# Moved divisions, a later first AV product, narrower waits and a split last row block in an attention and FP4 MLP layer

**Profile.** How to read it: one execution, slowest core, us unless ns; L and a number is a source line. 1 busy time by engine, 2 the same in 40 slices (tenths; PEclk the granted TensorE clock), 3 DMA queues, 4 the chain that set the end, 5 groups by cost and what they waited for, 6 DMA issues and landing times.

```text
span 1367.6 us, 18907 instructions; the slowest of 8 cores (1347.0 to 1367.6 us)
## 1 busy us (share of the span) xinstructions
PE 1187.2 (87%) x5856; PEld 461.5 (34%) x5856; DVE 1054.5 (77%) x1408; ACT 687.9 (50%) x803; POOL 194.9 (14%) x387
## 2 busy tenths in 40 slices
PE   3888898989888888888887779789999999999993
PEld 1322233323222222222222223244444444444441
DVE  2697888878878888787788448679987888888871
ACT  1076777868777878777778622312122221222212
POOL 2001111111111111111111123300011101111001
PEclk9999999999999999999999899989999999999997
DMA  9564545444354553645545836983333433324321
GB/s 145 108 152 106 123 105 120 121 104 130 81 118 107 111 138 104 140 112 147 139 130 132 216 119 213 325 253 83 86 86 83 115 83 86 86 76 107 83 63 57
DMA packets 179317, 167.33 MB, mean 122 GB/s; under 512 B 141842, under 2 KB 141842, under 8 KB 178324
## 3 DMA queue, kind: packets, MB, share of 16 engines
q1 hardware_dynamic: 164132, 127.97, 35.9%
q0 software_dynamic: 15088, 38.16, 11.8%
HBM read 111.30 MB, written 34.34 MB: 106 GB/s over the span
## 4 chain that ended last, share of the span: by engine, by line
PE 41%; DVE 26%; issue 13%; DMA 12%; ACT 4%; POOL 2%; DVEq 1%; POOLq 0%; ACTq 0%; SPq 0%
PE ps L1033 14%; PE ps L590 9%; PE ps L1102 6%; PE ps L470 5%; PE ps L426 4%; DVE AV L613 3%; DMA den_scr<-AV 3%; DMA cD<-den_scr 3%; PE ps L421 2%; DMA recD<-rec_scr 2%; DMA rec_scr<-cR 2%; DVE fr L234 2%; DVE attnT L636 2%; DVE SD L521 2%; DVE wst L239 2%
## 5 line engine op out<-in xcount | busy, mean ns | idle before, releaser
L562 ACT ACTIVATE PT<-ps,tab 128x1024 bf16<-128x1024 f32 x384 | 407.0, 1121 | 132.5 <-PE ps L470 130.7
L590 PE MATMUL ps<-PT,V 128*128 128x512 bf16 (+1 forms) x1280 | 318.6, 354 | 63.5 <-DVE AV L613 59.8
L470 PE MATMUL ps<-Q,KT 64*128 64x512 bf16 (+1 forms) x1280 | 210.5, 352 | 41.6 <-DVE SD L521 32.0
L1033 PE MATMUL ps<-wuT,x1qT 128*128 128x512 bf16 (+1 forms) x768 | 169.0, 363 | 10.6 <-DVE hb L1048 10.6
L426 PE MATMUL ps<-xTs,wqk 128*128 128x512 bf16 x512 | 149.7, 402 | 30.4 <-DMA xTs<-xT 17.2
L1033 PE MATMUL ps<-wgT,x1qT 128*128 128x512 bf16 (+1 forms) x768 | 168.0, 362 | 2.3 <-ACT sg L1043 2.1
L590 PEld LDWEIGHTS ps<-PT,V 128*128 128x128 bf16 x1280 | 91.3, 99 | 227.9 <-issue 214.2
L1102 PE MATMUL ps<-wdT,hqT 128*128 128x512 bf16 x704 | 154.6, 379 | 2.7 <-DMA hqT<-hq 2.7
L470 PEld LDWEIGHTS ps<-Q,KT 64*128 64x128 bf16 x1280 | 50.8, 94 | 234.0 <-issue 233.7
L859 ACT ACTIVATE junk<-ring 128x1024 bf16<-128x1024 f32 x16 | 16.9, 1057 | 197.2 <-DVE ring L1110 197.2
L1043 ACT ACTIVATE sg<-ps 128x512 f32<-128x512 f32 (+1 forms) x96 | 51.2, 553 | 127.7 <-PE ps L1033 110.1
(11 more groups left out here) (80 smaller groups left out, 1220.8 us busy)
## 6 DMA issues: line engine op xcount, KB each, us to landing
ring<-x_scr SPq DMA_DIRECT2D x32, 512.0 KB, 5.2
wst<-wg SPq DMA_DIRECT2D x22, 512.0 KB, 4.4
wst<-wu SPq DMA_DIRECT2D x22, 512.0 KB, 4.2
wst<-wd SPq DMA_DIRECT2D x16, 704.0 KB, 4.6
recD<-rec_scr POOLq DMA_DIRECT2D x64, 128.0 KB, 3.5
out<-ring POOLq DMA_DIRECT2D x16, 512.0 KB, 6.4
wg_scr<-wtr SPq DMA_DIRECT2D x22, 256.0 KB, 4.4
wu_scr<-wtr SPq DMA_DIRECT2D x22, 256.0 KB, 5.0
```

Of the source, the lines that this page charges most:

```text
L470: return op(TE, a, lambda e: e.matmul(out=out, lhsT=KT[hp % 2][r0:r0 + 64, kt * 128:(kt + 1) * 128], rhs=QR[u % 3][n][r0:r0 + 64, q0:q1], ...
L562: f = op(AC, k0, lambda e: e.activation(out=PT[ri], in_=src, func=AF.Exp, scale=scl), need)
L590: tok = op(TE, ka, lambda e, h=h, k=k, c0=c0, q0=q0, w=w: e.matmul(out=ps_ab[h][:, q0:q0 + w], lhsT=VV[g][:, k, hp % 4, 8 * h:8 * h + 128] ...
L1033: tk = fop(TE, t0, lambda e, i=i, wT=wT, pst=pst: e.matmul(out=pst[g][:, 0:F], lhsT=x1qT[tt % 2][:, i, :], rhs=wT[:, n0:n0 + nn, i, :], st ...
```

**Old kernel.**

- time, median of 3: 1366.99 us
- the profiled execution: its time / span of the slowest core: 1369.19 / 1367.6 us
- spans of the 8 cores: 1347.0 to 1367.6 us
- TensorE matmul busy: 1187.2 us (87%)
- VectorE busy: 1054.5 us (77%)
- ScalarE busy: 687.9 us (50%)
- GpSimd busy: 194.9 us (14%)

**Task.**

```python
def attn(x, ...):                       # 16 heads of 64, T = 2048, D = 1024
    q, k, v = x @ Wq.T + bq, x @ Wk.T + bk, x @ Wv.T + bv
    scores = einsum('bqhd,bkhd->bhqk', q, k) * hd ** -0.5
    scores = scores * exp(-alpha * abs(i - j))
    return softmax(scores) @ v @ Wo.T + bo
def fp4_linear(x, w):                   # both rounded to FP4 in blocks of 16
    return einsum('bsk,nk->bsn', fp4_quant_dequant(x), fp4_quant_dequant(w))
def ffn(x, ...):                        # inner width 2816
    h = silu(fp4_linear(x, w_gate)) * fp4_linear(x, w_up)
    return fp4_linear(h, w_down)
x = layernorm(x + attn(x, ...))
x = layernorm(x + ffn(x, ...))
```

**Modification.** Five edits. The first AV product of a unit has its place 2.6 steps behind its exp instead of 1.5. The reciprocal is 8 steps behind the unit's last AV product instead of 5.5 (19 for the last unit), and the division 18 instead of 14 (33 instead of 23 for the last unit), which is behind the next unit's two copies. The MLP's buffers hb, hq and hqT, which lie over the row buffers of Wo, wait for the stores of those row buffers that they overlap, each at its first use, instead of hb for all of them. The down products wait for the second transposed half only at the 12th of 22 steps. The last row block computes its two column halves one after the other and norms them by halves: statistics on VectorE, scaling of one half on ScalarE and of the other on VectorE, and two stores from two queues.

```diff
-            ka = max([k0 + (1.5 if first else 0.5), av_at[0] + 0.02]
+            ka = max([k0 + (2.6 if first else 0.5), av_at[0] + 0.02]
@@ put_norm
-            t3 = dv(ka + 5.5, 0.15, lambda e: e.reciprocal(out=cR, in_=cD), [t2, rec_st[0]])
+            kr = ka + 8.0 if u < NU - 1 else ka + 19.0
+            t3 = dv(kr, 0.15, lambda e: e.reciprocal(out=cR, in_=cD), [t2, rec_st[0]])
             recip[0] = t3
-            t4 = op(PO, ka + 5.6, lambda e: e.dma_start(
+            t4 = op(PO, kr + 0.1, lambda e: e.dma_start(
                 out=rec_d[s].rearrange("(p j) -> p j", j=8), in_=cR), [t3], sem=d_n3, k=16)
...
-                t5 = op(PO, ka + 5.7, lambda e, half=half: e.dma_start(
+                t5 = op(PO, kr + 0.2, lambda e, half=half: e.dma_start(
...
-            km = ka + 14.0 if u < NU - 1 else ka + 14.0 + 9.0
+            km = ka + 18.0 if u < NU - 1 else ka + 33.0
@@ MLP, waits
+        HB_WAS = ((), (0,), (0, 1))
+        HQ_WAS = ((1, 2), (2,))
+        HQT_WAS = ((3, 4), (4,))
...
-            old = [ch_.toks[4]] if ch_ is not None else gate + list(w_free.values())
+            old = [ch_.toks[4]] if ch_ is not None else gate + [w_free[i] for i in HB_WAS[hs]]
...
+                    was = [w_free[i] for i in HQT_WAS[tt % 2]] if tt < 2 else []
...
-                        [tok, fr_], sem=d_ht[half][tt % 2], k=16)
+                        [tok, fr_] + was, sem=d_ht[half][tt % 2], k=16)
...
-                      lambda: [hq_tr.get(idx - 2)], lambda: [], lambda: []]
+                      lambda: [hq_tr.get(idx - 2)] + (
+                          [w_free[i] for i in HQ_WAS[q]] if idx < 2 else []),
+                      lambda: [], lambda: []]
@@ job_d
+            final = tt == NTT - 1
+            order = [(it, c) for it in range(NIT) for c in range(2)]
+            if final:
+                order = [(it, c) for c in range(2) for it in range(NIT)]
+            tks = []
+            for it, c in order:
+                need = []
+                if (it, c) == (0, 0):
+                    need = [hq_tr[2 * tt], y_free[y][0]] + t_wd
+                elif (it, c) == (NIT // 2, 0):
+                    need = [hq_tr[2 * tt + 1]]
...
+            if final:
+                last_rows(row, ya, tks, ld, t0)
+                return
...
+        def last_rows(row, ya, tks, ld, t0):
+
+            hv = lambda a, h: a[:, 512 * h:512 * h + 512]
+            c = lambda i, j=1: stat2[:, i:i + j]
+            st = []
+            for h in range(2):
+                rt, t = urgent(t0 + 22 * SLOT * (h + 1), 0.63, lambda e, h=h: e.tensor_tensor(
+                    out=hv(row, h), in0=hv(ya, h), in1=hv(row, h), op=ALU.add), [tks[h], ld])
+                tk, t = urgent(t, 0.75, lambda e, h=h: e.bn_stats(
+                    out=c(6 * h, 6), in_=hv(row, h)), [rt])
+                st.append(tk)
...
+            n0 = fop(AC, t + 0.05, lambda e: e.activation(
+                out=hv(row, 0), in_=hv(row, 0), func=AF.Identity, scale=c(14), bias=c(15)), [tk])
+            n1, _ = urgent(t + 0.05, 0.6, lambda e: e.tensor_scalar(
+                out=hv(row, 1), in0=hv(row, 1), scalar1=c(14), scalar2=c(15),
+                op0=ALU.mult, op1=ALU.add), [tk])
+            for h, n in enumerate((n0, n1)):
+                fop((PO, SP)[h], t + 1.0, lambda e, h=h: e.dma_start(
+                    out=hv(out_r[NTT - 1], h), in_=hv(row, h)), [n], sem=d_fin[h], k=16)
```

More of the change, by code:

```diff
@@ L800, in build_program @@
         d_xt = sems("dXT", 2)
+        d_fin = sems("dFin", 2)
         d_ht = [sems("dHTa", 2), sems("dHTb", 2)]
@@ L1098, in job_d @@
             t0 = max(pe[0], y_free[y][1] + 0.01, a + 0.1)
[L1099 to L1107, removed]
+            final = tt == NTT - 1
[9 more added lines that the diff above has]
+                    need = [hq_tr[2 * tt + 1]]
+                last = it == NIT - 1 and (c == 1 or final)
+                tk = fop(TE, t0, lambda e, it=it, c=c: e.matmul(
+                    out=ya[:, c * 512:(c + 1) * 512], lhsT=hqT[tt % 2][:, it, :],
+                    rhs=wdT[:, 4 * c:4 * c + 4, it, :],
+                    start=(it == 0), stop=(it == NIT - 1)), need, signal=last)
+                if last:
+                    tks.append(tk)
             pe[0] = t0 + 44 * SLOT
             d_last[tt] = tk
+            if final:
+                last_rows(row, ya, tks, ld, t0)
+                return
             rt, t = urgent(pe[0] + 0.05, 1.25, lambda e: e.tensor_tensor(
@@ L1117, in job_d @@
             out_last[s] = sv
+        def last_rows(row, ya, tks, ld, t0):
[8 more added lines that the diff above has]
+                st.append(tk)
+            tk, t = urgent(t, 0.21, lambda e: e.bn_aggr(out=c(12, 2), in_=c(0, 12)), st)
+            tk, t = urgent(t, 0.15, lambda e: e.tensor_scalar(
+                out=c(0), in0=c(12), scalar1=-1.0, scalar2=None, op0=ALU.mult), [tk])
+            tk, t = urgent(t, 0.15, lambda e: e.tensor_scalar(
+                out=c(1), in0=c(13), scalar1=EPS, scalar2=None, op0=ALU.add), [tk])
+            tk = fop(PO, t + 0.05, lambda e: e.tensor_tensor(
+                out=c(14), in0=c(1), in1=nhalf, op=ALU.pow), [tk])
+            tk = fop(PO, t + 0.06, lambda e: e.tensor_tensor(
+                out=c(15), in0=c(0), in1=c(14), op=ALU.mult), [tk])
+            t += 1.0
+            n0 = fop(AC, t + 0.05, lambda e: e.activation(
[6 more added lines that the diff above has]
+                    out=hv(out_r[NTT - 1], h), in_=hv(row, h)), [n], sem=d_fin[h], k=16)
         for tt in range(NTT):
@@ L1148, in build_program @@
             op(SP, END, lambda e, r=r: e.wait_ge(d_rs[r].h, d_rs[r].n), [], signal=False)
+        for f in d_fin:
+            op(SP, END, lambda e, f=f: e.wait_ge(f.h, f.n), [], signal=False)
         p.finish()
```

**Forecast.** The prediction took attention to bound the kernel first, TensorE and VectorE waiting for each other once per unit. Its terms, 32 + 6 + 10 + 5 = 53 us, shaded to 49, gave 1318 us, between 1298 and 1342.

**Effect.** New time over old: 0.9603, so faster.

The changed kernel takes 1312.38 us (median of 4, 1309.72 to 1316.91) against 1367.37 us for the kernel before (1366.61 at the fastest). The ratio is 0.9603, 95% interval 0.9569 to 0.9637: faster by 55 us. In some executions the cores of one die or both show a lower granted clock and take some per cent longer (here one of the kernel before, 1444.18 us); ratios and comparisons leave them out.

The account below looks back on a forecast made before the run.

Parts of the forecast that it names:

- attention, to the last AV product: Attention: later reciprocal, division and first AV product cut TensorE's and VectorE's waits; 32 us counted of 128.
- Wo's head: Start of Wo: the last unit's reciprocal no longer holds VectorE 5.6 us before the first row is added; 6 us.
- Wo's end: Wo to MLP: the first MLP product no longer waits 11.79 us for the last x1 store; 10 us.
- tail: Last row block: halves on two engines, 7.8 to about 4.5 us, 3.5 counted; down products beginning on first transposed half, 1.5.
- clock: Whole kernel: granted clock in attention already 0.94 to 0.97, busier TensorE may lose some; savings shaded from 53 to 49 us.
- the prediction's own contrary case: Attention held by VectorE's queue, delayed products only move the stall; 21 us won elsewhere, 1346 us; within 2% had chance 0.17.
- 128 us of waits: Attention: TensorE's 59.8 us for copies plus VectorE's 46.8 us before the reciprocal and 21.8 us before the division.
- VectorE's two DMA waits: Attention: 46.8 us before the reciprocal, 21.8 us before the division, each for a DMA of the denominator's round trip.
- the copies before it also move ahead of a late division: Start of Wo: copies ahead of the first row no longer stand behind a division; part of the 6 us counted there.

**Why the prediction was right.**

The prediction was 1318 us, range 1298 to 1342; the kernel takes 1312.38 us against 1367.37 us before. It counted 53 us of savings, shaded to 49; 55 were measured. The cause it named, waits removed in attention above all, is right. That the sum came so close is in part luck, since its terms erred both ways:

| term | counted, us | measured, us |
|---|---|---|
| attention, to the last AV product | 32 | 38.4 |
| Wo's head, from there to the first row | 6 | 0.9 |
| Wo's end and the MLP together | 10 | 5.8 |
| tail | 5 | 6.7 |
| clock | -4 | TensorE's busy time fell by 12.7; not a term of its own |

**Main cause.** Attention, from the first copy of an AV result out of PSUM to the end of TensorE's last AV product, fell from 685.9 to 647.5 us, 38.4 of the 55 us. (To the last copy it is 691.2 to 648.3 us, but 4.5 us more of that lie in the last copies, which no longer stand behind a waiting division.) Most of it is VectorE's reciprocal and division, moved from 5.5 and 14 steps to 8 and 18 steps behind the unit's last AV product. They sit in an in-order queue ahead of what TensorE needs next: the reciprocal waits for a round trip through DRAM, and the division, which waits for little, takes 1.4 us ahead of the multiplied diagonal scores and of the next copies. Shown on kernels whose transposing DMAs were replaced by plain ones (683.5 us in the kernel before and 638.2 us in the kernel after, by the same cut): with the reciprocal alone back attention took 670.1 us, and VectorE's wait for the denominators rose from 21.4 to 64.8 us; with the division back as well and every quantization operation kept where the kernel after has it, 712.1 us, while that wait stayed at 64.0 us; with reciprocal and division back and the quantization planned anew around them, as the kernel before has it, 669.9 us. The last is what this part is worth inside the change: 31.7 of 45.3 us.

The Trainium skill's page "DMA: Bandwidth & Descriptors", section "Rules for kernel authors", says to issue a DMA early and to wait on its semaphore late. The runs agree: with the wait 2.5 steps earlier attention was 31.9 us longer. The same page of the Trainium skill, section "Anatomy of one DMA — SWDGE (gpsimd) path", gives a DMA about 2 us of fixed cost whatever its size; the traces agree for the quick ones only: the transfers of 2 to 4 KB through the denominator scratch landed in 1.6 to 6.2 us in the kernel before and in up to 11.0 us in the kernel after, and it is the slow ones that a place in the queue has to cover.

**The later first AV product: right in direction, smaller than its wait suggests.** The prediction put first TensorE's 59.8 us before the first AV product, waiting for VectorE's copies. That wait did fall to 14.2 us. But with only this part undone (on the plain-DMA kernel after) attention was 16.2 us longer, while the wait grew by 32 us: less waiting for the copies was in part paid with more waiting for the multiplied diagonal scores (26.7 us with the later product, 13.7 with the earlier one). That was the mechanism of the prediction's own contrary case, that delayed products merely move the stall, and it was half true for this part. The two parts nearly add: undoing this one costs 16.2, undoing the moved reciprocal and division 31.7, the sum of 47.9 beside the 45.3 us of both.

**Attention's term: right in kind, 6 us too small.** The prediction took 32 of 128 us of waits, a quarter, by judgment, and looked for the benefit in VectorE's two DMA waits and TensorE's wait for the copies. It did not count TensorE's wait for the diagonal scores, 31.7 us before and no less after, though this is the wait that grows when the reciprocal is early (49.0 us with the reciprocal alone back, against 26.7), nor what a ready operation costs by its own place in the queue. It also missed that the edit makes the planner set every quantization operation anew. This did no good: with the old order and the late places attention took 633.7 us against 638.2. It matters only where the places are early: 669.9 us with the old order, 712.1 us with the new.

**The clock: wrong way.** The prediction took 4 us off because busier TensorE might lose clock, and said that nothing but waits would be removed. The granted clock of the slowest core rose from 0.956 to 0.970, and TensorE's busy time for the same 5856 products fell from 1187.2 to 1174.5 us. The rows at the MLP's beginning show how a wait costs clock: behind a wait of 5.03 us the granted clock was 0.50 and eight products took 2.72 us, where the same eight take 1.46 us in the running stream. How much of the 55 us came this way was not separated from the waits themselves.

**Wo's head: almost nothing saved.** Counted as 6 us. From TensorE's last AV product to the first row added are 11.0 us instead of 11.9. VectorE no longer waits there 5.63 us for the last unit's reciprocal, but the division of the unit before it now stands behind the last copies and ahead of the first row, and waits 10.5 us for its broadcast. The step that failed is "the copies before it also move ahead of a late division": they do, by some 5 us (from 5.8 to 0.8 us behind the last product), but the late division is still ahead of Wo. With reciprocal and division early, on the plain-DMA kernels, the stretch took 5.9 us instead of 9.6.

**Wo's end: right wait, half of it given back.** The first hb product had waited 11.79 us for a store of a buffer that it does not reuse. The stretch from the last row added to the first hb product fell by 13.2 us, more than the 10 counted, but the MLP behind it grew by 7.4 us, so 5.8 us are left. The trace shows the new wait: VectorE 8.09 us for the load of a next x1 block, which was issued right behind the loads of the down weights and took 22.9 us to land, and TensorE 5.03 us behind it. Before, the same load took 18.3 us beside the same loads and nobody waited, because VectorE came to it later. It is no matter of transposing DMAs: with plain ones the growth is as large (434.2 to 440.8 us) and the wait is there (8.32 us on the slowest core, for a load that took 28.5 us). The old wait thus ran in part beside weight loads that bind anyway; this is read from the traces, and the waits for the stores were not put back alone.

**Tail: right.** 5 us counted, 6.7 measured. From the start of the last add to the end of the scaling are 4.3 us instead of 7.8, where about 4.5 were expected. That the remainder comes from down products that begin on the first transposed half is not shown; the two were not run apart.

**What to carry to other kernels.**

In an in-order queue, look at what stands behind an operation as well as at what it waits for: an operation that nobody needs soon belongs behind the next ones that another engine is idle for, even when it could run at once. A wait removed from one engine is worth what comes out at the end of the loop that it belongs to; here 32 us of a wait were worth 16, and an 11.8 us stall was worth 5.8. When stages are cut at an operation that the change moves in its queue, as the last copies here, cut them at another engine's milestone too: the sign of a stage can depend on it. Moving operations in a kernel whose planner fills other work around them changes two things; hold the filled work fixed in one run before naming the cause, and plan it anew in another to learn what the move is worth.

**What the runs showed of the hardware that was not expected.**

Replacing 108 transposing DMAs by plain ones of the same bytes changed attention by 1.8 us in the kernel before (691.2 to 689.4) and by 9.3 us in the kernel after (648.3 to 639.0), by one profiled execution each; the kernels' ratios to the kernel before moved from 1 to 0.9947 and from 0.9603 to 0.9496. The tighter schedule is more sensitive to them. One such DMA held SyncE's queue for 14.78 us in the kernel after (1.22 us at 873.32), while two loads of weights, 2816 KB each, were landing.

After a stall of 5.03 us, eight products of 128x384 took 2.72 us, where the same eight take 1.46 us in the running stream; the granted clock from 870.8 to 873.6 us was 0.50, the lower of its two levels, and 1.00 from 860 to 865 us, ahead of the stall. In the stretch from 868 to 920 us of the kernel before, on core 7, which holds a stall of 12.4 us, the granted clock was 0.87. So a stall of TensorE costs more than its own length.

A load of 512 KB issued right behind two loads of 2816 KB each in the same queue landed after 22.9 us, with a median of 5.2 us for all 32 such loads of the kernel.
